# Constant rows of a four-layer graph kernel made from VectorE row sums and transposes, with loads in order of first use and written-out fill schedules

**Trace summary.** How to read it: one execution, slowest core, us unless ns; L and a number is a source line. 1 busy time by engine, 2 the same in 40 slices (tenths; PEclk the granted TensorE clock), 3 DMA queues, 4 the chain that set the end, 5 groups by cost and what they waited for, 6 DMA issues and landing times.

```text
span 609.8 us, 16541 instructions
## 1 busy us (share of the span) xinstructions
PE 579.3 (95%) x3944; PEld 529.8 (87%) x3944; DVE 543.9 (89%) x2303; ACT 490.0 (80%) x1563; POOL 465.7 (76%) x832
## 2 busy tenths in 40 slices
PE   4879999999999999999999999999999999999972
PEld 2658999999999999999999999999999999999862
DVE  3498899999999999999999999999999999898882
ACT  2366788888888888888888888888888888888764
POOL 1367888888888888888888888888887888886641
PEclk9899999999999999999999999999999999999995
DMA  8503012220402223130212313040221312000000
GB/s 286 167 1 107 17 70 53 71 88 4 140 17 71 89 71 88 52 107 2 96 62 72 88 70 88 6 152 3 71 88 69 89 60 64 36 3 27 11 35 35
DMA packets 18094, 41.53 MB, mean 68 GB/s; under 512 B 4304, under 2 KB 4816, under 8 KB 18000
## 3 DMA queue, kind: packets, MB, share of 16 engines
q1 hardware_dynamic: 18000, 40.48, 20.5%
HBM read 32.05 MB, written 8.42 MB: 66 GB/s over the span
## 4 chain that ended last, share of the span: by engine, by line
PE 83%; POOL 6%; issue 5%; DVE 2%; SPq 2%; DMA 1%; ACT 1%; POOLq 0%; DVEq 0%; ACTq 0%
PE bank_l L468 9%; PE bank_conv L468 9%; PE bank_conv L469 9%; PE bank_l L469 9%; PE bank_conv L471 9%; PE bank_l L471 9%; PE bank_agg L491 8%; PE bank_sh L491 8%; PE bank_l L491 4%; PE bank_l L486 4%; PE bank_adj L461 2%; POOL rstd_l L1171 2%; PE bank_adj L542 2%; DMA wl<-in_w_l 1%; POOL s_l1a L1176 1%
## 5 line engine op out<-in xcount | busy, mean ns | idle before, releaser
L1171 POOL TENSOR_TENSOR rstd_l<-var_eps_l,minus_half 128x1 f32<-128x1 f32 x192 | 123.0, 651 | 38.4 <-ACT squares_l L700 38.3
L700 ACT ACTIVATE squares_l<-y,shift_l 128x256 f32<-128x256 f32 x128 | 64.5, 504 | 24.9 <-DVE shift_l L776 24.9
L468 PE MATMUL bank_l<-wl_hi,ax_hi 128*128 128x256 f32 x256 | 72.8, 305 | 3.6 <-DVE ax_lo L1023 2.8
L1171 POOL TENSOR_TENSOR rstd_l1a<-var_eps_l1a,minus_half 128x1 f32<-128x1 f32 x64 | 36.4, 568 | 46.8 <-ACT squares_l1a L700 46.8
L491 PEld LDWEIGHTS bank_sh<-s_l1a,h 128*128 128x128 f32 x512 | 66.9, 191 | 5.7 <-POOL s_l1a L1176 2.6
L491 PE MATMUL bank_sh<-s_l1a,h 128*128 128x128 f32 x512 | 67.9, 276 | 1.5 <-POOL s_l1a L1176 1.5
L469 PE MATMUL bank_l<-wl_lo,ax_hi 128*128 128x256 f32 x256 | 67.2, 285 | 0.0
L468 PE MATMUL bank_conv<-w_hi,sh_hi 128*128 128x256 f32 x256 | 64.3, 283 | 0.0
L469 PE MATMUL bank_conv<-w_lo,sh_hi 128*128 128x256 f32 x256 | 64.1, 283 | 0.0
L700 ACT ACTIVATE squares_l1a<-h,shift_l1a 128x512 f32<-128x512 f32 x64 | 46.4, 725 | 19.2 <-DVE shift_l1a L776 19.2
L1226 POOL TENSOR_TENSOR xt_lo<-xt_in,xt_hi 128x256 fp32r<-128x256 f32 x64 | 48.2, 754 | 17.3 <-ACT xt_hi L617 17.3
(11 more groups left out here) (134 smaller groups left out, 2095.9 us busy)
## 6 DMA issues: line engine op xcount, KB each, us to landing
x_in<-in_x_nodes SPq DMA_DIRECT2D x16, 512.0 KB, 4.6
out_x<-out_st SPq DMA_DIRECT2D x16, 512.0 KB, 5.5
xt_in<-in_x_feats SPq DMA_DIRECT2D x15, 512.0 KB, 3.7
a_in<-in_adj_rows SPq DMA_DIRECT2D x16, 256.0 KB, 5.8
at_in<-in_adj_cols SPq DMA_DIRECT2D x16, 256.0 KB, 5.7
deg_row<-degrees_dram SPq DMA_DIRECT2D x15, 256.0 KB, 4.8
w_raw<-in_w_t SPq DMA_DIRECT2D x2, 256.0 KB, 3.1
w<-in_w_t SPq DMA_DIRECT2D x1, 512.0 KB, 7.4
```

The costliest lines, as they stand in the source:

```text
L468: pe.matmul(psum, hi[c], w_hi[:, c], start=(c == 0), stop=False)
L700: act.activation(squares[n][:, r], Y[n][:, r], ACT.Square, scale=WIDTH[n] ** -0.5, bias=shift[n][:, r:r + 1], accum_out=var_eps[n][:, r:r ...
L1171: pool.tensor_tensor(rstd[n][:, r:r + 1], var_eps[n][:, r:r + 1], minus_half[:], ALU.pow).then_inc(rstd_ready[n], 1)
```

**Starting point.**

| what | value |
|---|---|
| time, median of 3 runs | 613.69 us (608.91 to 614.3) |
| the profiled execution, its time | 611.55 us |
| the profiled execution, its span | 609.8 us |
| TensorE busy, share of the span | 579.3 us, 95% |
| VectorE busy | 543.9 us, 89% |
| ScalarE busy, GpSimd busy | 490.0 us, 465.7 us |
| busy of TensorE in 0 to 10, 10 to 20, 20 to 30, 30 to 40, 40 to 50, 50 to 60 us | 3.46, 6.50, 10.00, 7.45, 8.99, 9.57 us |
| busy of VectorE in the same six stretches | 3.85, 5.08, 3.42, 9.27, 7.84, 9.09 us |
| W1's column sums on TensorE (their load is what they waited for) | start 11.98 us, 3.75 us |
| aggregation of layer 0, graphs 0 and 1, first matmuls | 17.84 us, 30.14 us |
| last late load landed (waited for by ScalarE and TensorE) | 19.3 us |
| mean granted clock of TensorE in 20 to 30 us | 0.85 |
| VectorE scalar_tensor_tensor on 128x512 (u); dot product on 128x256 (junk) | 742 ns; 425 ns |
| VectorE tensor_reduce on 128x512 (deg), at 6.91 us | 0.69 us |
| TensorE busy in 570 to 580, 580 to 590, 590 to 600 us | 8.98, 7.11, 5.51 us |

**Reference program.**

```python
x = layernorm(x + relu(concat([x, (adj @ x) / max(deg, 1e-6)]) @ W0.T))        # L0
h = layernorm(relu(hyper(x, adj, W1, b1)), gamma, beta)                        # L1
x = layernorm(x + hyper(h, adj, W2, b2) + x)
x = layernorm(x + (adj @ (x @ Wl2 + bl2)) / deg)                               # L2
Wh = x @ Wl3                                                                   # L3
e = leaky_relu(Wh @ a[:256] + (Wh @ a[256:]).T, 0.2)
att = softmax(where(adj > 0.5, e, -9e15), axis=1)
x = layernorm(x + elu(att @ Wh))
# hyper(x): Dn * (H @ (Be * (H.T @ (x @ W.T)))) + b, with H = adj != 0
```

**Modification.** Three parts. First, the constant rows of W2 and of layers 2 and 3: VectorE multiplies and sums the weights in their other orientation along the free axis (two extra copies of weights are loaded, w2 and w_l2_t, with gamma, beta and the attention vector broadcast over the partitions), and TensorE turns the resulting columns into rows with twelve 128x128 transposes. W1's column sums stay on TensorE. Second, the loads are issued in order of first use, and their one semaphore is split into three (w2_loaded, w2_rows_loaded, wl_loaded). Third, the order of the stages: the fill is written out call by call on each engine, and the steady step of each engine is reordered. On TensorE the written-out fill begins with W1's column sums and the first graph's adjacency, ahead of l0_project(0). The step of TensorE differs from the one before, taken cyclically, in that l3_aggregate stands ahead of adjacency.

```diff
 # loads, in order of issue
             for c in range(KT):
                 sp.dma_start(w0_raw[:, c], w0_t[:, c]).then_inc(w0_loaded[c], 16)
+            sp.dma_start(identity[:], ident).then_inc(ident_loaded, 16)
             load_adj(0)
-            sp.dma_start(identity[:], ident).then_inc(ident_loaded, 16)
+            sp.dma_start(x_in[:, 0, 0], x[0][:, 0]).then_inc(x00_loaded, 16)
+            sp.dma_start(w1[:], w1_t).then_inc(w1_loaded, 16)
             sp.dma_start(xt_in[:, 0, 1:GROUP], x_t[0][:, 1:GROUP]).then_inc(xt_loaded[0], 16)
-            sp.dma_start(x_in[:, 0], x[0]).then_inc(x_loaded[0], 16)
-            sp.dma_start(w1[:], w1_t).then_inc(w1_loaded, 16)
+            sp.dma_start(x_in[:, 0, 1:GROUP], x[0][:, 1:GROUP]).then_inc(x_loaded[0], 16)
             load_adj(1)
             sp.dma_start(b1_row[:], b1.partition_broadcast(P)).then_inc(b1_loaded, 16)
-            late = ((gamma_col[:], gamma), (beta_col[:], beta), (attn_col[:], attn),
-                    (w2_raw[:], w2_t), (wl3_t[:], w_l3_t),
-                    (b2_row[:], b2.partition_broadcast(P)), (wl2[:], w_l2),
-                    (bl2_row[:], b_l2.partition_broadcast(P)), (wl3[:], w_l3))
-            for dst, src in late:
-                sp.dma_start(dst, src).then_inc(late_loads, 16)
+            for dst, src in ((gamma_col[:], gamma_c), (w2_g[:], w2_t)):
+                sp.dma_start(dst, src).then_inc(w2_loaded, 16)
+            for dst, src in ((w2_rows[:], w2), (gamma_row[:], gamma.partition_broadcast(P)),
+                             (beta_row[:], beta.partition_broadcast(P)),
+                             (b2_row[:], b2.partition_broadcast(P))):
+                sp.dma_start(dst, src).then_inc(w2_rows_loaded, 16)
+            for dst, src in ((attn_row[:], attn.partition_broadcast(P)), (wl3[:], w_l3), (wl3_t[:], w_l3_t),
+                             (wl2_t[:], w_l2_t), (wl2[:], w_l2), (bl2_row[:], b_l2.partition_broadcast(P))):
+                sp.dma_start(dst, src).then_inc(wl_loaded, 16)
 # TensorE
-            def constant_rows():
-                pe.wait_ge(an_ready, GROUP)
-                pe.wait_ge(late_loads, 16 * LATE)
-                for c in range(HT):
-                    pe.matmul(bank_conv2[:, 0:F], beta_col[:, c:c + 1].to_broadcast([P, P]),
-                              w2_raw[:, c], start=(c == 0), stop=(c == HT - 1))
-                for a in range(2):
-                    for c in range(KT):
-                        col = attn_col[:, a * KT + c:a * KT + c + 1]
-                        pe.matmul((bank_l2, bank_l3)[a][:, 0:F], col.to_broadcast([P, P]),
-                                  wl3_t[:, c], start=(c == 0), stop=(c == KT - 1))
-                pe.wait_ge(w2_scaled, 1)
-                for c in range(HT):
-                    mm = pe.matmul(bank_sh[:, 0:F], ones_col[:].to_broadcast([P, P]),
-                                   w2_gamma[:, c], start=(c == 0), stop=(c == HT - 1))
-                mm.then_inc(rows_made, 1)
-                column_sums(bank_l2[:, F:2 * F], wl2, wl_sums_made)
-                column_sums(bank_l3[:, F:2 * F], wl3, wl_sums_made)
+            def w2_constant_rows():
+                pe.wait_ge(w2_cols_made, 2)
+                for c in range(KT):
+                    pe.transpose(chunk(bank_sh, c), w2_cols[:, c:c + 1].to_broadcast([P, P]), identity[:])
+                for c in range(KT):
+                    mm = pe.transpose(chunk(bank_conv2, c), w2_cols[:, KT + c:KT + c + 1].to_broadcast([P, P]),
+                                      identity[:])
+                mm.then_inc(rows_made, 1)
+            def layer_constant_rows():
+                pe.wait_ge(wl_cols_made, 1)
+                pe.wait_ge(an_ready, GROUP)
+                for i, psum in enumerate((bank_l2, bank_l3)):
+                    for c in range(KT):
+                        pe.transpose(chunk(psum, c), wa_cols[:, i, c:c + 1].to_broadcast([P, P]), identity[:])
+                    for c in range(KT):
+                        mm = pe.transpose(chunk(psum, KT + c), wl_sums[:, i, c:c + 1].to_broadcast([P, P]),
+                                          identity[:])
+                mm.then_inc(wl_rows_made, 1)
...
+            def fill():
+                w1_column_sums()
+                adjacency(0)
+                first_degree_rows()
+                adjacency(1)
+                l0_project(0)
+                adjacency(2)
+                l0_aggregate(0)
+                l0_project(1)
+                conv1_aggregate(0)
+                w2_constant_rows()
+                adjacency(3)
+                l0_aggregate(1)
+                conv1_product(0)
...
+                conv2_aggregate(0)
+                conv1_product(1)
+                conv2_product(0)
+                layer_constant_rows()
+                l0_project(3)
...
 # VectorE
+            def weighted_sums(out, w, row, products):
+                for c in range(KT):
+                    ins = dve.tensor_tensor_reduce(products[:, c], w[:, c], row, 1.0, 0.0,
+                                                   ALU.mult, ALU.add, out[:, c:c + 1])
+                return ins
+            def gamma_columns():
+                dve.wait_ge(w2_rows_loaded, 4 * 16)
+                weighted_sums(w2_cols[:, 0:KT], w2_rows, gamma_row[:],
+                              out_st[:, 0].rearrange("p (c t) f -> p c (t f)", c=KT)).then_inc(w2_cols_made, 1)
+            def beta_columns():
+                dve.wait_ge(w2_rows_loaded, 4 * 16)
+                weighted_sums(w2_cols[:, KT:2 * KT], w2_rows, beta_row[:],
+                              out_st[:, 1].rearrange("p (c t) f -> p c (t f)", c=KT)).then_inc(w2_cols_made, 1)
+            def layer_columns():
+                dve.wait_ge(wl_loaded, 6 * 16)
+                for a in range(2):
+                    weighted_sums(wa_cols[:, a], wl3, attn_row[:, a], junk[:, a])
+                dve.tensor_reduce(wl_sums[:, 0], wl2_t[:], AX.X, ALU.add)
+                dve.tensor_reduce(wl_sums[:, 1], wl3_t[:], AX.X, ALU.add).then_inc(wl_cols_made, 1)
```

More of the change, by code:

```diff
@@ L19, with build @@
 GROUP = 4
-def build(nc, x, x_t, adj, adj_t, ident, w0_t, w1_t, b1, gamma, beta, w2_t, b2, w_l2, b_l2,
-          w_l3, w_l3_t, attn, degrees_dram, out):
+def build(nc, x, x_t, adj, adj_t, ident, w0_t, w1_t, b1, gamma_c, gamma, beta, w2_t, b2, w_l2, b_l2,
+          w_l2_t, w_l3, w_l3_t, attn, w2, degrees_dram, out):
     G, P, _, F = x.shape
@@ L71, in build @@
         ones_col = sb("ones_col", [P, 1])
+        buffer_free = sb("buffer_free", [P, 2])
         minus_half = sb("minus_half", [P, 1])
@@ L170, in build @@
         b1_loaded = sem("b1_loaded")
-        late_loads = sem("late_loads")
+        x00_loaded = sem("x00_loaded")
+        w2_loaded = sem("w2_loaded")
+        w2_rows_loaded = sem("w2_rows_loaded")
+        wl_loaded = sem("wl_loaded")
         consts_set = sem("consts_set")
@@ L293, in loaded @@
             eng.wait_ge(sems[g // GROUP % 2], g // (2 * GROUP) * 16 + 16)
-        def run(step, lead, drain):
-            for s in range(-lead, GRAPHS + drain):
-                step(s)
         def stage(f, s, lag, *which):
@@ new lines, in w1_column_sums @@
+                for c in range(KT):
+                    mm = pe.matmul(bank_conv1[:], ones_col[:].to_broadcast([P, P]), w1[:, c],
+                                   start=(c == 0), stop=(c == KT - 1))
+                mm.then_inc(w1_sums, 1)
+            def w2_constant_rows():
[6 more added lines that the diff above has]
+                mm.then_inc(rows_made, 1)
@@ L454, in first_degree_rows, with adjacency @@
                 mm.then_inc(degree_rows_made, 1)
-            def adjacency(g):
+            def adjacency(g, ahead=-7):
                 i, j = g // GROUP % 2, g % GROUP
@@ L459, in adjacency @@
                 group_made(pe, w_col_ready, g)
-                bank_free(g, adj_kept, e_att_ready, -7)
+                bank_free(g, adj_kept, e_att_ready, ahead)
                 pe.matmul(bank_adj[:, 0:P + 2], h_t[:, i, j], s_rhs[:, i, j],
@@ L493, in aggregate, with conv1_aggregate @@
                 mm.then_inc(ready, 1)
-            def conv1_aggregate(g):
+            def conv1_aggregate(g, ahead=-3):
                 made(pe, s_l0_ready, g)
-                bank_free(g, z_split, ax_split, -3)
+                bank_free(g, z_split, ax_split, ahead)
                 aggregate(bank_agg, y0[:, g % 2], s_l0[:, g % 2], KT, sx_done)
@@ L523, in conv2_product, with l2_aggregate, l2_product @@
                               [chunk(sh_lo[:, r], c) for c in range(HT)], w2_hi, w2_lo, conv2_done)
-            def l2_aggregate(g):
+            def l2_aggregate(g, ahead=2):
                 made(pe, an_l1b_ready, g)
-                bank_free(g, ax_split, z_split, 2)
+                bank_free(g, ax_split, z_split, ahead)
                 aggregate(bank_agg, y1[:, g % 2], an_l1b[:, g % 2], KT, ax_done)
-            def l2_product(g):
+            def l2_product(g, ahead=-2):
```

(261 more changed lines are left out.)

161 lines of the change are left out of this document (58 added, 103 removed).

**Effect.** The kernel now needs 1.1% less time.

| | before | after |
|---|---|---|
| median of 12 executions | 613.45 us (608.91 to 615.05) | 606.34 us (603.39 to 607.83) |
| ratio of the medians, 95% interval | | 0.9893 [0.987, 0.9915] |
| profiled execution, its time | 611.55 us | 607.49 us |
| profiled execution, its span | 609.8 us | 605.7 us |

A forecast was written before the change was run, and what follows sets the result against it. The prediction took TensorE to bound the kernel between start and end. Steady part and drain unchanged, the fill 7.5 us earlier less 2 us lost, 5.5 us net, took about 612.5 us to 607 us, range 599 to 613 us.

The forecast's parts named there:

- The steady steps cost what they did: 64 steady steps: matmuls of a graph unchanged, cyclic order nearly so, hence no change in their cost.
- 5.5 us net from the fill: Fill: graph 0's aggregation for convolution 1 starts 7.5 us earlier, less 2 us lost to VectorE's added work.
- an earlier start of graph 0's aggregation for convolution 1: Fill, TensorE: this aggregation starts at about 22 us instead of 29.47 us, 7.5 us earlier.
- VectorE's added passes: Fill: new passes and reductions on VectorE, in all 6.1 us, partly in idle time; 2 us of the gain lost.
- the twelve transposes: Fill, TensorE: they replace 9.3 us of constant rows at about 3.2 us, removing 6.1 us of work.
- The drain keeps its time: End of the kernel: the drain keeps its lags and its time, so no change there.
- The counter-case: Steady steps: VectorE's thin slack makes TensorE wait 0.15 us in each of 64, 9.6 us; about 617 us; slower by over 1%: 0.09.

**Why the total came out right and its parts did not.**

The prediction was 607 us (599 to 613) and the kernel took 606.34 us, but the path to the number was wrong in two places that cancelled. That the total came out right is luck: the steady part gave about 5.8 us where none was forecast, and the fill gave under 1 us where 5.5 us were forecast.

**"The steady steps cost what they did": wrong, and it is the main cause of the gain.** With the matmuls of a graph unchanged and TensorE busy all the time, the prediction gave the steady part nothing. It gave most of the 7.1 us: a graph took 8.613 us instead of 8.704, which is 5.8 us over 64 graphs; 4.8 us of it were counted between graph 8 and graph 61, from ScalarE's copies of each graph's first projection. Two causes share it, each worth 0.75% when it stands without the other.

- The first is not written in the diff. New and removed tiles moved the data tiles in SBUF, the on-chip memory, by an odd multiple of 64 bytes against the weights. In the kernel before, with one unused 64-byte tile added and nothing else, the time fell from 612.9 to 608.04 us (ratio 0.9925 [0.9897, 0.9953]), and the distance of the back-to-back float32r matmuls of 256 columns from 0.1199 to 0.1146 us. Moving only the float32r stationary tiles did the same (607.39 us, 0.1143 us); moving all tiles, weights too, did nothing (612.39 us, 0.1199 us).
- The second is the rest of the change, above all the new order of the steady steps. With the placement of before put back, the changed kernel still took 608.15 us against 612.9, at 8.653 us a graph, and TensorE's wait for the layer 3 scores from GpSimd between 100 and 520 us fell from 2.4 to 0.2 us. With the old steady order put back on the new placement it took 608.73 us (0.9946 against 0.9893 for the whole change). Part of this difference is not the order's: the distance of those matmuls also rose from 0.1145 to 0.1160 us, while the kernel before with the 64 bytes has the same old order and 0.1146 us. The two gains do not add up: 0.064 us a graph by the placement alone and 0.051 us by the rest alone made 0.091 us together, and the wait for the scores came back from 0.2 to 1.4 us, which is 0.025 us a graph.

Under TensorE's full busy share lay distances between matmuls and waits of weight loads of 0.2 us, neither of which is idle time of TensorE in the profile. The wait for the scores stands in the trace of the kernel before (2.4 us, twelve times); the effect of the placement does not.

**"5.5 us net from the fill": mis-sized, it was 0.8 us in the profiled executions.** The forecast was 7.5 us from an earlier start of graph 0's aggregation for convolution 1, less 2 us for VectorE's added passes. The start came true: 22.04 us instead of 29.47, where the forecast said about 22. More of TensorE's work went than forecast: from start to start the sixteen matmuls of constant rows took 8.5 us and the twelve transposes 1.2 us, not 3.2. (The four transposes that the 3.2 us were scaled from took 1.05 us in the kernel before and 0.60 us in the changed one.) The price taken off was the wrong one. VectorE's added passes were blamed in advance; most of what cost the time was a 2 KB store of degrees that needed 8.06 us instead of 2.59, behind larger loads, and a fill order of GpSimd in which the split of graph 2's features, which TensorE needs next, stood behind the row that waits for that store. TensorE idled 4.4 us and had a granted clock of 0.66 (mean, 30 to 40 us), part of it at 1.2 instead of 2.4 GHz. With the call that scales graph 4's adjacency by that row moved behind six others in GpSimd's fill, the kernel took 600.9 us (0.9812 against 0.9893), the clock of that stretch was 1.00, and graph 8 was reached 4.8 us earlier. That is 5.6 us ahead of the kernel before, as much as was forecast. The Trainium skill, page "DMA: Bandwidth & Descriptors", section "Queues, rings and completion order", says that a transfer's semaphore increment lands only after every earlier write of that DMA engine. By that rule a tiny store issued behind large loads is reported late, and the traces agree (2 KB took 2.59 to 4.34 us with the loads of before and 7.54 to 9.17 us with the new ones), though no run changed the loads alone. New loads, rows and fill as they are made no difference that can be measured: the changed kernel in the old steady order (0.9946) stands no better than the kernel before with the 64 bytes (0.9925).

**"The drain keeps its time": not shown to be wrong.** Between the two profiled executions 1.5 us of the 5.6 us lead were gone at the end: from the copy of graph 61's first projection to the end it took 61.8 us before and 63.3 us after. But four kernels with the stages of before, which differ only in where their tiles lie, have 61.8, 62.1, 62.8 and 63.8 us there, and the changed kernel with one call moved in its fill has 61.1 us. The difference goes with when the half clock of the end began (13.5 us ahead of the end in the kernel before, 22.0 us in the changed one, 21.2 and 13.7 us in the kernels with 63.8 and 61.1 us). What sets that was not tested.

**The counter-case** had VectorE's thin slack turn the new order into a wait of TensorE of 0.15 us a graph, about 617 us in all. VectorE did get fuller in the steady part (145.56 of 150 us against 142.24), but TensorE stayed full (150.00 of 150 us) and its wait for the scores got shorter.

**What to carry to other kernels.**

Adding or removing a tile moves all that follow. When a kernel is bound by TensorE, compare the matmul count per stretch and the mean time of one form between the two traces before the code is given the credit, and try an unused 64-byte tile ahead of the stationary operands: here, on its own, it was worth as much as the rest of the change on its own (0.75% each). A busy share of 100% is no proof that the steady part cannot get faster. And in an in-order fill, no engine should meet a value that takes a round trip through memory ahead of work that doesn't need it; here that trip's store took 8.06 us where it had taken 2.59 us behind fewer loads.

**What the hardware showed that was not expected.**

- Back-to-back float32r matmuls of 128x128 by 256 columns, each with a new stationary operand, start 0.1195 to 0.1199 us apart when stationary and streamed tiles lie at the same offset modulo 128 bytes (0 and 0, or 64 and 64) and 0.1143 to 0.1160 us apart when the stationary ones lie 64 further. In the second case each run of 18 goes at 0.114 or at 0.118 us, and the mean depends on how many go at which. The products with the low and high parts of ax3, which lie at 32 modulo 64 bytes in all these kernels, gained little: from the start of the matmul ahead of these six to the start of the one behind them, seven distances, the median is 0.830 us in the kernel before and with every tile moved, and 0.822 us with all data tiles 64 bytes on or the stationary ones alone. The 512-column products of convolution 1 went slightly the other way: seven distances took 1.494 us before, 1.516 us with all data tiles 64 bytes on, and 1.504 us with the stationary tiles alone.
- The Trainium skill, page "TensorE: Matmul & The Clock Gate", section "Step-by-step: what each phase is for", says that TensorE has two independent read ports and that loading the next tile's weights does not take SBUF read bandwidth from the running matmul. Here the distance of two matmuls changed by about 5 ns with where the two operands lie to one another (0.1199 against 0.1146 us), which full independence of the two does not account for; the measurement decides. The mechanism was not told apart.
- TensorE was granted half its clock, 1.2 instead of 2.4 GHz, from 30.7 to 37.5 us (mean 0.66 between 30 and 40 us). It fell towards the end of 4.4 us without work, and the first 512-column matmuls behind them took 0.63 us instead of 0.39, so a hole in the fill cost more than its length. How much more varied: with the same fill and the old steady order the mean of that stretch was 0.83. With that hole closed it was 1.00.
